# A third place for the q and k rings of the second attention layer, and ring loads that begin when the row has landed

### Which function is being tuned?

```python
xn = layernorm(x)
s = attn0(xn)            # 16 heads of 16, 4 k/v groups, sqrt-distance bias, causal softmax, @ Wo
g = silu(ffn0(xn))       # silu(x@W1.T) * (x@W3.T), Walsh-Hadamard over 1024, @ W2.T
x = x + s * g
xn = layernorm(x)
s = attn1(xn)            # differential attention, below
g = silu(ffn1(xn))       # shared gated ffn (352) + 8 experts (176), top 2 by sigmoid scores
x = x + s * g

def attn1(x):            # H = 16, D = 8
    q = (x @ Wq.T).reshape(B, T, 2*H, D).transpose(0, 2, 1, 3) * D ** -0.5
    k = (x @ Wk.T).reshape(B, T, 2*H, D).transpose(0, 2, 1, 3)
    v = (x @ Wv.T).reshape(B, T, H, 2*D).transpose(0, 2, 1, 3)
    a = softmax(q @ k.T + causal).reshape(B, H, 2, T, T)
    o = (a[:, :, 0] - lam * a[:, :, 1]) @ v
    o = o * rsqrt(mean(o*o) + 1e-5) * g * (1 - LAMBDA_INIT)
    return o.reshape(B, T, 256) @ Wo.T
```

### What does the change do?

Layer 1 gets a third place for its rings: place 2 is the memory of the first layer's turned tokens (`xnT[0]`, for q) and of the first layer's last k ring (`kring[0]` place 3, for k). GpSimd zeroes the tokens after tile 7 of layer 0, and the k ring during unit 10, in each batch. The place of unit u is (u - 4) % 3. SyncE now waits until the row of unit u has landed, then issues the ring loads of unit u+2 and the load of up weights; the row of unit u+1 comes behind them. The order around units 4 and 5, ahead of `rest_of_unit`, stays.

```diff
 def q_slot(u):
-    return (0, 1, 1, 0)[u] if u < UNITS[0] else u % 2
-def k_slot(u):
-    return u if u < UNITS[0] else u % 2
+    return (0, 1, 1, 0)[u] if u < UNITS[0] else (u - UNITS[0]) % 3
...
-        s_ringn = [sem("ring_even_loaded", 16 * 5 * 4), sem("ring_odd_loaded", 16 * (2 + 5 * 4))]
+        s_ring[UNITS[0] - 1] = sem("ring_of_last_unit_loaded", 32)
+        s_ring1 = [sem(f"ring_in_place_{i}_loaded", 80 * len(range(i, UNITS[1], 3))) for i in range(3)]
+        s_tz = sem("third_ring_zeroed", 1)
+        s_kz = sem("last_k_ring_zeroed", 1)
...
+        def q_of(u):
+            if u >= UNITS[0] and q_slot(u) == 2:
+                return xnT[0][:].rearrange("p a k n -> p (a k) n")
+            return qring[layer_of(u)][:, q_slot(u)]
+        def k_of(u):
+            if u < UNITS[0]:
+                return kring[0][:, u]
+            return kring[0][:, UNITS[0] - 1] if q_slot(u) == 2 else kring[1][:, q_slot(u)]
...
                 def rest_of_unit(u):
                     j = TILE_AFTER[u]
+                    sp.wait_ge(s_mrow[1], so_far(s_mrow[1], 16 * u))
+                    if u + 2 < U_ALL:
+                        if u == UNITS[0]:
+                            sp.wait_ge(s_tz, so_far(s_tz, 1))
+                        sp.wait_ge(s_sc, so_far(s_sc, PACKS * u))
+                        ring_load(sp, u + 2)
                     if j + 2 < J_ALL:
                         up_load(sp, j + 2)
-                    if not last_of_layer(u) and not last_of_layer(u + 1):
-                        sp.wait_ge(s_sc, so_far(s_sc, PACKS * (u + 1)))
-                        ring_load(sp, u + 2)
                     if not last_of_layer(u):
                         max_row(sp, u + 1)
...
                     if u == 1:
+                        if b:
+                            sp.wait_ge(s_kz, before(s_kz, 1))
                         ring_load(sp, UNITS[0] - 1)
...
                     for kt in range(NT - 1):
                         pool_distances(pool, u, kt)
+                pool.wait_ge(s_u, so_far(s_u, HT[0] - 1))
+                nc.gpsimd.memset(xnT[0][:].rearrange("p a k n -> p (a k n)").bitcast(F32), 0.0).then_inc(s_tz, 1)
                 for half in (0, 1):
                     pool_norm(pool, 1, half)
...
+                        if u == U_ALL - 2 and kt == 1 and more_batches:
+                            pool.wait_ge(s_sc, so_far(s_sc, PACKS * u))
+                            nc.gpsimd.memset(kring[0][0:MROW, UNITS[0] - 1, :].bitcast(F32), 0.0).then_inc(s_kz, 1)
```

More of the change, by code:

```diff
@@ L367, in ring_load @@
             w = u - U0[l]
-            s, ks = q_slot(u), k_slot(u)
-            done = s_ring[u] if u in RINGS_AHEAD else s_ringn[u % 2]
+            done = s_ring[u] if l == 0 else s_ring1[q_slot(u)]
             if l == 0:
@@ L373, in ring_load @@
                     wait_images(sp, 0, 2 if w < 2 else 3)
-                sp.dma_start(qring[0][r:r + 48, s, :, :].bitcast(F32),
+                sp.dma_start(q_of(u)[r:r + 48].bitcast(F32),
                              q_img[0][4 * w:4 * w + 4].rearrange("g r n -> r g n")).then_inc(done, 16)
-                sp.dma_start(kring[0][r:r + 48, ks, :].bitcast(F32), k_img[0][w]).then_inc(done, 16)
+                sp.dma_start(k_of(u)[r:r + 48].bitcast(F32), k_img[0][w]).then_inc(done, 16)
             else:
@@ L379, in ring_load @@
                 for g in range(G4):
-                    sp.dma_start(qring[1][32 * g:32 * g + 32, s, g, :].bitcast(F32), q_img[1][4 * w + g]).then_inc(done, 16)
-                sp.dma_start(kring[1][:, ks, :].bitcast(F32),
+                    sp.dma_start(q_of(u)[32 * g:32 * g + 32, g, :].bitcast(F32), q_img[1][4 * w + g]).then_inc(done, 16)
+                sp.dma_start(k_of(u).bitcast(F32),
                              k_img[1][4 * w:4 * w + 4].rearrange("g r n -> (g r) n")).then_inc(done, 16)
@@ L390, in wait_ring @@
                     eng.wait_ge(s_ring[u], before(s_ring[u], 32))
-            else:
-                first = (4, 3)[u % 2]
-                eng.wait_ge(s_ringn[u % 2], so_far(s_ringn[u % 2], 16 * sum(2 if layer_of(i) == 0 else 5 for i in range(first, u + 1, 2))))
+            elif u < UNITS[0]:
+                eng.wait_ge(s_ring[u], so_far(s_ring[u], 32))
+            else:
+                eng.wait_ge(s_ring1[q_slot(u)], so_far(s_ring1[q_slot(u)], 80 * ((u - UNITS[0]) // 3 + 1)))
         def max_row(sp, u):
@@ L397, in max_row @@
             sp.wait_ge(s_mc[k], so_far(s_mc[k], n + 1))
-            sp.dma_start(qring[layer_of(u)][MROW:MROW + 1, q_slot(u), :, :].rearrange("a g (t n) -> a (g t) n", t=NT)
+            sp.dma_start(q_of(u)[MROW:MROW + 1].rearrange("a g (t n) -> a (g t) n", t=NT)
                          .bitcast(F32), mneg[:].bitcast(F32)).then_inc(s_mrow[k], 16)
@@ L461, in pe_max_pack @@
         def pe_max_pack(pe, u, i):
-            l, s, ks = layer_of(u), q_slot(u), k_slot(u)
+            l = layer_of(u)
             k, done = mx(u)
@@ L470, in pe_max_pack @@
             for g in range(g0, g0 + heads):
-                last = nc.tensor.matmul(bk[:, (g - g0) * w:(g - g0 + 1) * w], qring[l][0:MROW, s, g, qt * P:(qt + 1) * P],
-                                        kring[l][0:MROW, ks, 0:w], start=True, stop=True)
+                last = nc.tensor.matmul(bk[:, (g - g0) * w:(g - g0 + 1) * w], q_of(u)[0:MROW, g, qt * P:(qt + 1) * P],
+                                        k_of(u)[0:MROW, 0:w], start=True, stop=True)
             if l == 1 and heads == 1:
@@ L505, in pe_score_pack @@
             nc.tensor.matmul(SC[n % 2][:, 0:heads * w].rearrange("p (g n) -> p g n", g=heads),
-                             kring[l][:, ks, kt * P:(kt + 1) * P],
-                             qring[l][:, s, g0:g0 + heads, kt * P:T], start=True, stop=True).then_inc(s_sc, 1)
+                             k_of(u)[:, kt * P:(kt + 1) * P],
+                             q_of(u)[:, g0:g0 + heads, kt * P:T], start=True, stop=True).then_inc(s_sc, 1)
         def pe_pv(pe, u, kt):
```

### What does the profiler show before the change?

The page is one execution under the profiler, slowest core; times in us unless marked ns, Lnnn a source line. Parts: engine busy times, 40 slices in busy tenths (PEclk is TensorE's granted clock), DMA queues, the critical chain, the costliest instruction groups (busy, mean ns, idle before and its releaser), DMA issues.

```text
span 2236.7 us, 33238 instructions
## 1 busy us (share of the span) xinstructions
PE 2005.8 (90%) x11874; PEld 1438.9 (64%) x11874; DVE 1411.2 (63%) x3219; ACT 885.2 (40%) x1749; POOL 664.7 (30%) x831
## 2 busy tenths in 40 slices
PE   4299899998999899998999999999899988999898
PEld 2157667676666767576675765757666676667666
DVE  5475665666655676656757577565665666655674
ACT  2252552425433353334524245252552425433352
POOL 3341431324322242223413234131331323322331
PEclk8599999999999999999999999999999999999999
DMA  7723424243331533216332352424323153311530
GB/s 259 263 64 114 138 67 109 76 155 107 86 80 58 184 101 104 57 52 194 91 95 66 102 155 68 109 76 141 115 67 97 65 178 102 92 56 58 181 104 15
DMA packets 105380, 240.47 MB, mean 108 GB/s; under 512 B 16824, under 2 KB 27064, under 8 KB 104960
## 3 DMA queue, kind: packets, MB, share of 16 engines
q1 hardware_dynamic: 85200, 173.44, 25.9%
q0 software_dynamic: 14256, 43.94, 6.6%
q10 hardware_dynamic: 5760, 20.97, 2.8%
HBM read 179.67 MB, written 57.82 MB: 106 GB/s over the span
## 4 chain that ended last, share of the span: by engine, by line
PE 67%; DVE 8%; DMA 8%; SPq 5%; issue 4%; ACT 3%; POOL 0%; ACTq 0%; DVEq 0%
PE bank L422 21%; PE bank L584 14%; PE bank L505 11%; PE bank L471 9%; DMA qring<-mneg 8%; PE bank L521 5%; SPq L380 4%; PE bank L603 2%; DVE nmax L762 2%; PE bank L478 2%; ACT probs L662 1%; DVE bank L759 1%; ACT shared L632 1%; DVE probs L777 1%; SPq L381 1%
## 5 line engine op out<-in xcount | busy, mean ns | idle before, releaser
L422 PE MATMUL bank<-xnT,upring 128*128 128x512 f32 (+1 forms) x2208 | 708.1, 406 | 1.4 <-DVE hbuf L799 1.4
L662 ACT ACTIVATE probs<-bank 128x512 f32<-128x512 f32 (+1 forms) x752 | 407.2, 557 | 391.9 <-PE bank L505 368.5
L505 PE MATMUL bank<-qring,kring 128*128 128x512 f32 (+1 forms) x1056 | 440.6, 420 | 106.3 <-DMA qring<-mneg 63.9
L762 DVE TENSOR_REDUCE nmax<-bank 128x2 f32<-128x512 f32 (+3 forms) x544 | 354.3, 659 | 205.5 <-PE bank L478 191.1
L471 PE MATMUL bank<-kring,qring 127*128 127x512 f32 (+3 forms) x1536 | 450.3, 346 | 23.1 <-DMA kring<-k_img 11.6
L422 PEld LDWEIGHTS bank<-xnT,upring 128*128 128x128 f32 x2208 | 406.6, 193 | 59.1 <-DVE hbuf L799 9.9
L759 DVE CUSTOM_DVE_ANT_0 bank<-bank,mask_strip 128x512 f32<-128x512 f32 (+1 forms) x512 | 320.0, 635 | 164.0 <-PE bank L471 162.8
L471 PEld LDWEIGHTS bank<-kring,qring 127*128 127x128 f32 x1536 | 278.3, 196 | 108.1 <-DVE nmax L759 20.1
L505 PEld LDWEIGHTS bank<-qring,kring 128*128 128x128 f32 x1056 | 206.3, 197 | 215.5 <-DMA kring<-k_img 73.2
L584 PE MATMUL bank<-wdown,hbuf 128*128 128x256 f32 x1408 | 327.6, 382 | 0.0
L584 PEld LDWEIGHTS bank<-wdown,hbuf 128*128 128x128 f32 x1408 | 260.4, 191 | 32.5 <-issue 1.7
(11 more groups left out here) (127 smaller groups left out, 1857.8 us busy)
## 6 DMA issues: line engine op xcount, KB each, us to landing
upring<-up_img SPq DMA_DIRECT2D x136, 512.0 KB, 4.5
upring<-up_img ACTq DMA_DIRECT2D x40, 512.0 KB, 5.2
q_img<-probs SPq DMA_DIRECT2D x32, 512.0 KB, 3.7
qring<-q_img SPq DMA_DIRECT2D x256, 64.0 KB, 2.1
kring<-k_img SPq DMA_DIRECT2D x64, 256.0 KB, 3.5
qring<-q_img SPq DMA_DIRECT2D x32, 384.0 KB, 4.9
up_img<-hbuf POOLq DMA_DIRECT2D x22, 512.0 KB, 4.5
q_img<-probs SPq DMA_DIRECT2D x32, 256.0 KB, 4.6
```

Source lines behind the costliest of these rows:

```text
L422: last = nc.tensor.matmul(out_ap, part_a(a, pa, k), part_b(b, pb, k), start=(n == 0), stop=(n == len(steps) - 1))
L505: nc.tensor.matmul(SC[n % 2][:, 0:heads * w].rearrange("p (g n) -> p g n", g=heads), kring[l][:, ks, kt * P:(kt + 1) * P], qring[l][:, s, ...
L662: nc.scalar.activation(pr, pr if biased else scores, ACT.Exp, scale=scale).then_inc(s_exp, 1)
L762: nc.vector.tensor_reduce(nmax[:, u % 2, g0:g0 + heads, qt], MX[n % 2][:, 0:heads * w].rearrange("p (g n) -> p g n", g=heads), AX.X, ALU.m ...
```

### How fast was the old version?

| what | value |
|---|---|
| median of three runs | 2246.22 us |
| profiled execution, its own time / span | 2238.39 / 2236.7 us |
| TensorE matmul busy | 2005.8 us, 90% |
| VectorE / ScalarE / GpSimd busy | 63% / 40% / 30% |
| chain that ended last, by engine | PE 67%, DVE 8%, DMA 8%, SPq 5%, issue 4%, ACT 3% |
| the same by line, extract | DMA qring<-mneg 8%, SPq L380 4%, SPq L381 1% |
| issue to landing, L399 (the row) | 1.8 / 2.6 / 4.7 us (least, median, most), 96 times |
| zeroing of 128x2048 f32 on GpSimd (L959, in the setup) | 1.80 us |

### Did it help?

Change in run time: -2.5%.

The changed kernel takes 2183.27 us (median of four runs) against 2244.34 us for the kernel before in the same comparison: ratio 0.9745, 95% interval 0.9725 to 0.9764. That is 2.55% faster, or 57 us (53 to 62); the two medians by themselves lie 61 us apart, and the interval holds both. The forecast was 2182 us. The profiled execution of the changed kernel took 2183.14 us with a span of 2181.4 us, 55.3 us shorter than the span of before.

The account below looks back on a forecast made before the run. TensorE was taken to bound the kernel, its matmuls busy for 90% of the span. Row waits 56 plus clock 13 less 5 for zeroings and new waits gave 64 us less: 2182 us, range 2168 to 2208.

Parts of the forecast that it names:

- the row was late because of the ring loads ahead of it: Ends of layer-1 units: SyncE issues ring loads first, so the row is issued some 0.4 us late and lands behind their data.
- rows would land in 1.8 to 2.2 us and leave residues of 4 us: Row waits of units 5 to 10: landing as at unit 11, so about 56 of 63.9 us go.
- the 2 to 5 us that the forecast gave to other rows: Part of TensorE's 63.9 us of row waits, about 2 to 5 us, taken to belong to other rows and to stay.
- the long wait has a second price in the clock: Behind the 2.63 us wait ahead of unit 5, granted clock 0.58 for 4 us: 1.7 us a batch, 13 us in all.
- the zeroings and the new waits cost 5 us: Two GpSimd zeroings a batch, the longer 1.8 us, and new small waits: 5 us charged for all.
- the forecast's way to a slower kernel: Row latency not from ring loads, zeroing delays second layer's norm in 8 batches: about 2264 us; slower by over 0.3%: 0.02.
- the ring itself was the late one: Rival for rings loaded a unit early, row behind: ring's wait hidden behind the row's; 2183 to 2195 us, no chance given.

### Why was the prediction right, and where its terms were off?

**Main cause.** The kernel was held up at the ends of layer-1 units by a small transfer, the row of negated maxima, which SyncE issued only behind the five ring loads of a later unit. With the third place those loads are issued when the row of unit u has landed, long before the row of unit u+1 is ready. In the profiles TensorE's waits for rows fell from 63.9 to 21.9 us, 42.0 us, and its busy time from 2005.8 to 1994.8 us, 11.0 us, by the clock. Together that is 53.0 of the 55.3 us by which the profiled span shrank; the other 2.3 us are spread. Against the kernel before, the change made it 2.55% faster, 57 us (53 to 62).

**That the row was late because of the ring loads ahead of it: right.** With the third place kept and the loads put back to their old moment, the kernel took 2243.2 us against 2242.5 us before. With rings loaded a whole unit ahead but still issued before the row, the ratio to the kernel before was 0.9961; with those two issues turned, so that the row went first, it was 0.9757, which is the gain of the change. Over the rows of units 5 to 10, those that had ring loads ahead of them, the median from issue to landing went from 2.8 us in the kernel before to 1.8 us in the changed kernel, and the issue came 0.34 us sooner after the start of the copy that makes the row (median 0.63 us before, 0.29 us after). Of the two the sooner landing is the larger part.

**That rows would land in 1.8 to 2.2 us and leave residues of 4 us: this step failed, above all for the row of unit 5.** The forecast had 56 us of row waits vanish; 42.0 us did. Of the 21.9 us that are left, 11.2 us stand ahead of unit 5 and 6.9 us ahead of units 6 to 10, together 18.1 us where 4 were allowed. The other 3.8 us belong to units 4 and 11, inside the 2 to 5 us that the forecast gave to other rows. The wait ahead of unit 5 went from 2.6 to 3.2 us only to 1.2 to 1.5 us. In the third batch its row took 3.3 us in place of 4.0 us (issued at 760.87 us of the span, needed at 762.8), while a 224 KB load of expert weights, issued from GpSimd's queue at 759.94 us, was moving. The transfers from 760.8 to 764.2 us of the changed kernel (the queue's packets, MB and share of the DMA engines; below it KB and us to landing):

```profile
q0 software_dynamic: 112, 0.26, 37.6%
...
gring<-gate_img POOLq DMA_DIRECT2D x1, 224.0 KB, 3.6
qring<-mneg SPq DMA_DIRECT2D x1, 8.0 KB, 3.3
```

The trace of the changed kernel has the same in every batch. It has 56 rows of units 5 to 11. In the 1.8 us behind their issue, 9 of them (unit 5 in all eight batches, unit 9 in one) met 140 KB or more of such weights, and landed in 3.0 to 3.4 us. A further 15 met a packet of the queues that the profile calls instruction (q8, q14): 12 of these landed in 2.4 to 3.2 us and three in 1.8 us. The 32 rows that met neither (at most 8 KB of weights) all landed in 1.81 to 1.82 us. One of the 12, at 808.86 us:

```profile
q8 instruction: 1, 0.02, 2.7%
...
xnT<-mneg SPq DMA_DIRECT2D x1, 8.0 KB, 3.2
```

No run took either kind of transfer away, so that they hold the row is a likely cause and not a shown one. I had measured the best landing at unit 11, where neither was moving, and taken it for all units.

**That the long wait has a second price in the clock: right, at about the size forecast.** Behind waits of 2.6 to 3.2 us the granted clock of the next 4 us was 0.50 to 0.68 in all eight batches, and with waits of 1.2 to 1.5 us it was 1.00 in all eight. The forecast was 13 us. Between the first score packs of units 5 and 6, TensorE's busy time summed over the eight batches went from 105.1 to 91.6 us, 13.5 us less. Over the whole span it fell by only 11.0 us, as the changed kernel has two new slow stretches in unit 11 (0.57 at 321.5 and at 1881.4 us) that cost 1.4 us each. With the old order put back at unit 4 alone the kernel was 1.67% faster than before in place of 2.55%; in its profile the waits ahead of unit 5 were 9.2 us longer than in the changed kernel and the matmuls busy for 8.8 us more. The Trainium skill, TensorE: Matmul & The Clock Gate, section What's actually happening, names two states of the clock, 1.2 and 2.4 GHz, and none between them, so that 0.57 is a mix of both. The trace agrees in that matmuls of 512 columns follow each other at 0.43 us in the slow part and at 0.23 us behind it.

**That the zeroings and the new waits cost 5 us: not borne out, and not ruled out.** With the place and the zeroings but without the new moment the kernel took 2243.2 us, a ratio of 1.0012 (0.9996 to 1.0027) to the kernel before: anything from nothing to 6 us. The profiles show no term of this kind. GpSimd is busy 18.6 us longer, off the path, and the forecast's way to a slower kernel, a zeroing that delays the second layer's norm, did not come about. The zeroing is the MEMSET, and the norm, at 709.75, waits for VectorE long after it:

```profile
690.79 1.31 POOL L805 TENSOR_TENSOR probs<-probs,shared 128x512 f32<-128x512 f32 x1
694.55 1.80 POOL L1551 MEMSET xnT<- 128x2048 f32 x1 [2.45 <-PE bank L433]
709.75 0.22 POOL L728 TENSOR_SCALAR rstd<-mv 128x2 f32<-128x2 f32 x1 [13.39 <-DVE mv L714]
```

**The sum.** Forecast: 56 of waits, 13 of clock, less 5, 64 us. Found in the profiles: 42 of waits, 11 of clock, 2 elsewhere, no cost seen, 55 us. The 14 us too many for the waits were made good in part by the 5 us charged and by the 2 us elsewhere, and the total of 64 lies just over the upper end of the measured gain. That the forecast of 2182 us comes within 2 us of the measured 2183.27 us is in part luck: the kernel before measured 2 us less in the comparison than the 2246.22 us from which the 64 were taken, and the medians lie 4 us further apart than the ratio says.

**Whether the ring itself was the late one.** Then the kernel would have been fast as soon as the rings landed early, whatever the order. Rings that land a unit early with the row still behind them gained 0.4%, some 7 us (2235.8 against 2242.5 us); 4 us of that are waits for the one row of a batch, that of unit 10, which this freed of ring loads. But the ring did have the same deadline: with two places and the row issued first, TensorE waited 161.1 us for k rings and the kernel took 2388.5 us (one run). So with this queue and this order of TensorE's work the third place is needed, as the freedom to load early, and brings nothing until the order uses it. Other ways to get the row out first, such as issuing it from another engine, were not tried.

### What carries over to other kernels?

When a small, late transfer gates the next stage, look at what its queue issues just ahead of it. Bulk loads there cost it twice, in issue time and in landing, so give them another buffer if their deadline is the same, and issue them at any moment that leaves the small one first: here it was as good to issue them right behind the row as to wait until it had landed. Count the clock as a term of its own where TensorE idles for some microseconds at a stretch, and take the landing time of a transfer at the very place where it will land, with what other queues move at that time, and not at the quietest one.

### What did the runs show that I had not expected?

- The length of the wait alone doesn't decide whether the clock falls. With unit 4 alone in the old order, waits of 2.19 us were followed by 0.64 and 0.57, while a wait of 2.74 us (ahead of 1821.83 us) and one of 2.48 us (ahead of 2082.20 us) were followed by 1.00. In the kernel with two places and the row first, TensorE kept 1.00 behind a wait of 3.34 us (ahead of 314.54 us) and fell to 0.59 behind one of 2.91 us (ahead of 1135.10 us). In the changed kernel none of the waits of 1.2 to 1.5 us ahead of unit 5 was followed by a slower clock, but the clock fell to 0.57 at 321.5 us with no longer idle time than 0.65 us in the 8 us before it. No run here shows what decides.
- Bulk data issued right behind a small transfer hardly slowed it, because they had hardly begun to move. With the row issued first and a ring right behind it, the rows of units 6 to 9 that landed in 1.8 us had landed before more than 14 KB of ring data had moved, though the first ring load was issued 0.69 us after the row (253.71 against 253.02 us at one unit end). That says nothing of a small transfer among bulk data in full flow; behind ring loads it took 2.7 us.
